# Expert layers: the choice of a tile's sets two tiles behind its normalising, its transpose three behind

**Trace summary.** One profiled execution on the slowest core, in us unless ns is written; L12 is line 12 of the kernel. 1 busy time (PEld: TensorE's weight loads), 2 busy tenths in 40 slices (PEclk: granted clock), 3 DMA queues, 4 the chain that ended last, 5 costly groups with the idle time before them and its releaser, 6 DMA issues.

```text
span 4339.0 us, 62026 instructions; the slowest of 8 cores (4263.7 to 4339.0 us)
## 1 busy us (share of the span) xinstructions
PE 3227.1 (74%) x22944; PEld 1875.3 (43%) x22944; DVE 1779.9 (41%) x2833; ACT 1311.5 (30%) x1697; POOL 536.9 (12%) x525
## 2 busy tenths in 40 slices
PE   5775467788778788888888788988766388758643
PEld 4541034455445454455445455555444133356310
DVE  3432132455445445444545555545545111135321
ACT  1441013333333343343343344443443000014310
POOL 0000000112112121111112211211222100000000
PEclk7987679899899899899999999999988677879775
DMA  2379974998997898888898899988998511222899
GB/s 81 101 254 326 330 240 146 274 287 248 269 302 238 249 302 261 244 283 274 251 288 267 260 294 277 282 284 261 252 271 251 167 53 48 73 88 99 289 334 326
DMA packets 410583, 1022.44 MB, mean 236 GB/s; under 512 B 50992, under 2 KB 100400, under 8 KB 398896
## 3 DMA queue, kind: packets, MB, share of 16 engines
q1 hardware_dynamic: 273968, 766.93, 57.7%
q10 hardware_dynamic: 135168, 243.17, 16.8%
q0 software_dynamic: 1152, 8.39, 0.6%
HBM read 481.58 MB, written 335.41 MB: 188 GB/s over the span
## 4 chain that ended last, share of the span: by engine, by line
DMA 32%; PE 29%; SPq 21%; DVE 9%; issue 7%; ACT 1%; DVEq 0%; ACTq 0%; POOL 0%; POOLq 0%
SPq L268 20%; DMA SCR<-gsl 10%; DMA SCR<-SCR 8%; PE PS L516 7%; PE PS L600 6%; DMA itb<-SCR 6%; DVE SCR L713 3%; PE PS L465 3%; PE PS L505 3%; PE PS L390 3%; DMA xs<-SCR 2%; PE PS L367 2%; DMA out<-SCR 2%; PE PS L404 2%; PE PS L481 1%
## 5 line engine op out<-in xcount | busy, mean ns | idle before, releaser
L339 POOL COPY SCR<-SCR 32x1024 f32<-32x1024 f32 x512 | 532.3, 1040 | 2851.4 <-DVE SCR L713 1623.5
L713 DVE STREAM_TRANSPOSE SCR<-SCR 128x2048 f32<-128x2048 f32 x256 | 576.6, 2290 | 473.8 <-DMA SCR<-SCR 395.7
L465 PE MATMUL PS<-SCR 64*128 64x512 f32 x2048 | 555.1, 663 | 254.5 <-DVE SCR L705 254.4
L854 ACT ACTIVATE SCR<-PS 128x1024 f32<-128x1024 f32 (+4 forms) x480 | 448.7, 935 | 947.1 <-PE PS L481 946.7
L516 PE MATMUL PS<-SCR 128*64 128x128 f32 x8192 | 562.0, 304 | 218.7 <-DMA SCR<-SCR 218.5
L705 DVE CUSTOM_DVE_ANT_0 SCR<-PS,SCR 128x1024 f32<-128x1024 f32 (+7 forms) x512 | 508.7, 1031 | 464.2 <-PE PS L465 252.8
L516 PEld LDWEIGHTS PS<-SCR 128*64 128x64 f32 x8192 | 533.6, 156 | 309.9 <-issue 309.9
L881 ACT ACTIVATE SCR<-SCR 128x2048 f32<-128x2048 f32 x256 | 509.5, 1992 | 44.7 <-DVE SCR L705 44.1
L481 PE MATMUL PS<-SCR 64*128 64x512 f32 (+4 forms) x1920 | 490.6, 585 | 27.9 <-ACT SCR L854 27.9
L505 PE MATMUL PS<-SCR 128*128 128x512 f32 x1024 | 472.2, 606 | 5.6 <-ACT SCR L919 5.6
L465 PEld LDWEIGHTS PS<-SCR 64*128 64x128 f32 x2048 | 204.9, 202 | 442.0 <-issue 427.1
(11 more groups left out here) (60 smaller groups left out, 1906.9 us busy)
## 6 DMA issues: line engine op xcount, KB each, us to landing
SCR<-SCR SPq DMA_DIRECT2D x1536, 128.0 KB, 4.1
gsl<-SCR ACTq DMA_DIRECT2D x352, 512.0 KB, 5.3
itb<-SCR SPq DMA_DIRECT2D x128, 512.0 KB, 16.3
SCR<-itb SPq DMA_DIRECT2D x32, 2048.0 KB, 30.3
SCR<-xnt SPq DMA_DIRECT2D x28, 2048.0 KB, 11.9
SCR<-f1r SPq DMA_DIRECT2D x16, 2048.0 KB, 9.5
SCR<-f2r SPq DMA_DIRECT2D x64, 512.0 KB, 17.0
SCR<-gsl SPq DMA_DIRECT2D x16, 2048.0 KB, 10.3
```

What stands on the lines that cost most here:

```text
L339: i = e.tensor_copy(AP(SB, SCRW * 32 * a + YB + 512 * a, [[SCRW, 32], [2048, 2], [1, 512]]), AP(SB, SCRW * 32 * a + XB + 512 * a, [[SCRW, ...
L465: i = e.matmul(PS[:, 1024 * h + 512 * b:1024 * h + 512 * b + 512], scr(QB + 6144 * (p % 2) + 128 * q, QB + 6144 * (p % 2) + 128 * q + 128, ...
L713: e.transpose(AP(SB, XB + 2048 * h, [[SCRW, 128], [512, 4], [32, 16], [1, 32]]), AP(SB, SB0 + 4096 * (n % 2) + 2048 * h, [[SCRW, 128], [32 ...
L854: e.activation(AP(SB, gb, [[SCRW, 128], [512, 2], [1, wd]]), AP(PSB, 2048, [[4096, 128], [512, 2], [1, wd]]), AF.Copy, scale=1.0).then_inc ...
```

**Timings so far.**

| what | value |
|---|---|
| time, three runs | 4431.01, 4423.26, 4329.86 us |
| the profiled execution's own time | 4340.85 us |
| its span, slowest core (core 7) | 4339.0 us |
| spans of the 8 cores | 4263.7 to 4339.0 us |
| TensorE, VectorE, ScalarE busy over the span | 74%, 41%, 30% |
| first expert layer's stage: first transpose to first dispatch | 15.78 to 142.81 us |
| the same stage in the last expert layer | 3787.59 to 3914.55 us |
| 13 to 60 us: TensorE busy, VectorE busy, granted clock | 27.47 of 47 us, 17.84 of 47 us, 0.75 |
| 60 to 100 us: the same | 23.70 of 40 us, 13.87 of 40 us, 0.68 |
| 100 to 142 us: the same | 22.93 of 42 us, 17.02 of 42 us, 0.86 |

**Task.**

```python
def ffn(x):                       # x: layer-normed, 2048 x 1024 per core
    grouped = x.reshape(B, g, 32, 1024)          # groups of t = 32 tokens, g = 64
    logits = einsum('bgtd,des->bgtes', grouped, controller)   # 32 experts x 4 sets
    logits = logits + linspace(0, 1e-6, 32)                   # tie break
    perm = logits == max(logits, axis=-3)        # the largest logit wins
    dispatched = einsum('bgtd,bgtes->bgesd', grouped, perm)
    inner = relu(einsum('bgesd,desf->bgesf', dispatched, f1) + bias)
    intermediate = einsum('bgesf,esfd->bgesd', inner, f2)
    return einsum('bgesd,bgtes->bgtd', intermediate, perm)
x = x + 0.5 * ffn(layernorm(x))
x = x + attention(layernorm(x))
x = x + 0.5 * ffn(layernorm(x))
```

**Patch.** Two loops get other bounds and other distances. The instructions themselves, their number and their buffers stay.

```diff
         def pe_ffn(e, l):
-            for i in range(NT + 2):
+            for i in range(NT + 3):
                 if i < NT:
                     pe_hT(e, l, i)
                 if 1 <= i <= NT:
                     pe_logits(e, l, i - 1)
-                if i >= 2:
-                    pe_perm(e, l, i - 2)
+                if i >= 3:
+                    pe_perm(e, l, i - 3)
...
         def dve_ffn(e, l):
             dve_hnorm(e, l, 0)
-            for i in range(NT + 2):
+            for i in range(NT + 4):
                 if i + 1 < NT:
                     dve_hnorm(e, l, i + 1)
                 if i < NT:
                     dve_h(e, l, i)
-                if 1 <= i <= NT:
-                    dve_choose(e, l, i - 1)
-                if i >= 2:
-                    dve_perm(e, l, i - 2)
+                if 2 <= i <= NT + 1:
+                    dve_choose(e, l, i - 2)
+                if i >= 4:
+                    dve_perm(e, l, i - 4)
```

**Effect.** Faster: a run takes 3.4% less time than it did.

The changed kernel takes 4237.06 us in the median of six executions (4203.71 to 4311.73), the kernel before 4392.47 us (4329.86 to 4431.01). The ratio is 0.9656 (95% interval 0.9547 to 0.9764): faster, by about 3.4%. The ratio leaves out disturbed executions, in which the cores of a die show a lower granted clock and which both medians hold. The profiled execution of the changed kernel took 4203.71 us, that of the kernel before 4340.85 us. One more execution of the changed kernel, which the median does not hold, took 4158.34 us.

A forecast was written before the change was run, and what follows sets the result against it. TensorE and VectorE taking turns bound the opening stage; overlapped, 15 x 4.3 + 6.4 = 71 us instead of 127.0, 112 us less for two layers. From 4330 to 4341 us, a little lost, this gives 4235 us, range 4205 to 4310.

The forecast's parts named there:

- the mechanism that the prediction gave: Opening stage of each expert layer: choice of tile i-1 precedes normalising of tile i+1; two tiles back, the engines overlap.
- after a few tiles: TensorE in the opening stage: densely fed, its clock rises, cutting its turn from about 5.8 to about 3.1 us.
- The mean turn: One tile's turn in the opening stage after the change, taken as 4.3 us on the mean.
- The old turn: Opening stage before: about 1.94 + 3.5 us of TensorE plus 3.6 to 4.05 us of VectorE, some 9 us.
- tail of 6.4 us: End of the opening stage: one transpose, two logits and the tail, added to 15 x 4.3 us.
- the busier engine: Sets the new turn's length: VectorE about 3.7 us; TensorE about 5.8 us at low clock, 3.1 us at high.
- little of the gain lost later: After the stages: a small, unsized part of the 112 us gain given back, leading to 4235 us.
- The way to the other side: Opening stage: clock stays low, turn 5.8 us, stage 95 us or more, about 4275 us; within 2% had chance 0.23.

**Why the prediction was right, and which of its terms was off.**

The prediction was 4235 us with a range of 4205 to 4310 and a chance of 0.76 for faster by over 2%. The median is 4237.06 us, the ratio 0.9656 (0.9547 to 0.9764). "The stage" is the one that opens each expert layer, from the transpose of tile 1 to the first dispatch; it went from 127.03 to 56.70 us in the first layer and from 126.96 to 56.80 us in the last.

**The cause.** The gain comes from the choice of a tile standing behind the normalising of the tile after next on VectorE. Before, VectorE did not normalise tile i+1 until it had the logits of tile i-1, and these stood on TensorE behind the transpose of tile i. So each engine stood still while the other worked: 74.7 us of VectorE's and 54.1 us of TensorE's stage of 127.03 us. With the change, 5.2 and 7.9 us of 56.70 us. The place of the choice does it: with the choice moved one tile further back, and the masking that must follow it, the stages took 57.5 and 56.8 us (mean of the cores) and the kernel 4233.8 us, ratio 0.9723 (0.9633 to 0.9813). With the choice left in its place and only the transpose of the choice and the masking moved, both waits stayed, and on the four cores read the first stage took 118.5 to 129.3 us. This was the mechanism that the prediction gave. The Trainium skill, on its page "PSUM — Partial Sum Buffer" in the section "Engine vs sequencer instructions", states that VectorE's queue is strictly first in, first out. The trace agrees: a tile was normalised (L620) at 50.30 us, behind a choice (L627) that waited 5.62 us for its logits until 47.47 us, although ScalarE had finished the tile's reciprocal (L798) at 41.82 us.

**The clock rises with the new order.** The prediction expected the granted clock to rise "after a few tiles", once TensorE is fed densely. It rose at once: the granted clock over the stage went from 0.76 and 0.74 to 1.00 and 0.97, and while tile 1's transpose still took 1.94 us, from the next tile on it took 1.04 to 1.07 us (core 7). (The granted clock of 1.00 does not show the slow start: from 15.73 to 20.00 us it reads 1.00 too.) That the clock is a cause and not only a companion was shown in the old order: with 16 added transposes a turn in TensorE's waiting time the clock rose to 1.00 and the stage fell from 127.0 to 103.2 us, with more work done. So some 23 of the 70 us per layer are to be had by the clock alone in the old order, and some 47 us need the new order. The Trainium skill describes on "TensorE: Matmul & The Clock Gate", section "HAM oscillation — how this bites in real kernels", a kernel whose waits for a transfer return TensorE to the low clock at each tile. Here the waits were for VectorE, up to 4.3 us long. The trace agrees for most turns and not for all: 12 of the 16 transposes in the stage before took 1.94 us, but three took 1.06 us, one of them right behind the longest wait of 4.26 us. And with only the transpose of the choice and the masking moved, one core kept a clock of 1.00 for 27 us with waits of 3.9 us in each turn. So these runs show that waits of this length go with the low clock in most turns, not that they bring it about each time.

**The mean turn was mis-sized.** The old turn was put at some 9 us and measured 8.6 us on the mean, which is near. For the new one the mean is where the sum went wrong. The prediction took 4.3 us for the mean turn, between the 3.7 us that it gave VectorE and the 5.8 us that it gave TensorE at the low clock. A turn measured 3.53 us, and 50.2 / 14 = 3.6 us on the mean with the first turns. It also counted 15 turns where the measured interval, which began with tile 1, holds 14. Its tail of 6.4 us was right (6.5 us). So the stage, put at 15 x 4.3 + 6.4 = 71 us, measured 14 x 3.6 + 6.5 = 57 us, and the gain was 70 us per layer and 140 us in all, not 56 and 112.

**VectorE bounds the new turn.** At the high clock the prediction had VectorE as the busier engine, with 3.7 us against 3.1 us. This held. Two more maskings a tile lengthened the turn from 3.53 to 4.19 us, by the 0.66 us by which they push back what follows, and the stage to 63.1 us.

**The agreement of the total is partly luck.** The saving was under-rated by 28 us; with the measured saving the prediction's own sum comes to 4207 us, and the profiled execution took 4203.71 us, just below the range of 4205 to 4310. The median lies near 4235 us because it also holds slower executions, of 4253.52 to 4311.73 us. The "little of the gain lost later" was hardly there: the long stretch between the two stages took 3606.7 us before and 3606.4 us after, and the part behind the last stage grew by 2.7 us, on the mean of the cores.

**The way to the other side** (clock stays low, stage of 95 us or more, a gain of 60 us) did not happen: with the new order and no work added, the longest stage on any core took 59.3 us. What a turn of the new order costs at the low clock, no run shows.

**What to carry to other kernels.**

Where two engines take turns over a tile and each runs in the order of its own loop, look at what stands behind a wait in that order: an operation whose inputs are ready, held by one that waits for the other engine's newest result. Put the waiting consumer one tile further back. Here the mean turn fell from 8.6 us, in which the engines took turns, to 3.6 us, about what VectorE alone needs; part of that is the clock. Moving only the transpose of the choice and the masking, which held nothing up, took away neither wait. Price the engine that waited at either clock that its rows show, and price short operations of VectorE by the distance of their starts.

**What the runs showed of the hardware.**

- Feeding TensorE useless work made a stage shorter: 224 more matmuls (618 instead of 394) and 103.23 us instead of 127.03 us, because the granted clock went from 0.76 to 1.00 and the logits of a tile from up to 3.62 to 1.95 us. This is the stage alone: no ratio of the whole kernel came out of it.
- The high clock did not always go with the busier TensorE. In the old order, with the transpose of the choice and the masking alone moved, core 3 was granted 1.00 from 45.70 to 72.90 us with TensorE busy 11.66 of 27.20 us and 3.9 us of wait in each turn. From 16.55 to 45.70 us the same core had 0.77 with TensorE busy 18.00 of 29.15 us.
- In the new order a somewhat lower clock cost little. With the choice and its masking alone moved, the mean granted clock was 0.84 on core 3 and 1.00 on core 7 in the first stage, and the stages took 59.3 and 56.1 us. In the old order, with the transpose and the masking alone moved, cores at a mean of 0.84, 0.76 and 0.65 took 118.5, 125.96 and 131.75 us.
- Back to back, the 128x256 masking from PSUM on VectorE shows 0.42 us of busy time, but the next instruction starts 0.33 us after it.
- The long stretch between the two stages had a lower granted clock in the profiled execution after (0.84 on core 7, before 0.88), with TensorE busy 2957.2 instead of 2825.8 us, and was 3652.9 us long instead of 3644.8. On the mean of the cores its length did not change, so the lower clock cost nothing that can be seen. Whether it follows from the change was not tested; the cores of the experiments' profiled executions show 0.82 to 0.88 there too.
